# Causal attention: normalised probabilities in four buffers, their product on GpSimd, transposes at the end of a step

## The chip, the cores and the metric

The kernel runs on one core of a Trainium2 chip. The metric is the device time of one execution in microseconds (us), the median of several runs.

## The reference

The model takes 128 samples of 128 tokens with 64 features. It has five parts that add to h one after the other: a tokeniser, an attention with L1 distances, routed layers, causal attention and a mixture of eight experts. The change touches causal attention, which sees the layer norm of h:

```python
q = (x @ Wq + bq).reshape(b, t, h, e)
k = (x @ Wk + bk).reshape(b, t, h, e)
v = (x @ Wv + bv).reshape(b, t, h, e)
scores = jnp.einsum('bihe,bjhe->bhij', q, k) / jnp.sqrt(jnp.asarray(e, jnp.float32))
i = jnp.arange(t)[:, None]
j = jnp.arange(t)[None, :]
scores = jnp.where(j >= i, -jnp.inf, scores)
scores = jnp.where(i == 0, 0.0, scores)
att = jax.nn.softmax(scores, axis=-1)
att = jnp.where(i == 0, 0.0, att)
out = jnp.einsum('bhij,bjhe->bihe', att, v).reshape(b, t, h * e)
return out @ Wu + bu
```

There are 8 heads of 64 features. A token sees only earlier tokens, and the first token's attention is zero.

## The kernel before

Everything is 32-bit float. h stays in SBUF, with tokens on the partitions. Causal attention runs after the routed layers and before the experts. It takes one sample in a step, four samples (CG) in a group; `run` calls `step(n, slot, b)` with group n and b = 0 to 3, a few groups written out ahead of and behind a hardware loop of two groups. t = 4n + b is the sample of the step. `there` tells whether a sample exists. Each engine has such a `step` of its own, executes it strictly in the order in which it is written, and meets the others only through semaphores.

In step t the engines do the following.

- TensorE: the scores of sample t+2 into banks 2 and 3 (L1615); the eight transposes of the normalised probabilities of sample t into banks 4 and 5 (L1623); q and k of one pair of heads for four samples, six steps ahead, into banks 0 and 1 (L1638); in step 1 the transposes of the normalised input (L1646), in step 2 the output product of the group before (L1655), in step 3 its transposes (L1662); attend, v times the transposed probabilities of sample t, into bank 6 (L1671); in steps 1 and 3 v of two samples, again into banks 0 and 1 (L1682).
- VectorE: reciprocal of the row sums of sample t (L1507), the product of probabilities, reciprocal and `later`, a column that is 0 for the first token (L1509); in step 2 the copy of xT (L1515), in step 3 that of uT (L1520); the mask added to the scores of sample t+2 (L1525), their negated maximum (L1528); in steps 0 and 2 the copies of q and k with scale and bias (L1531, `QK_ON_VECTOR`); in step 3 the two additions to h (L1536, L1538). `layer_norm_start` stands in step 1, `layer_norm_end` and the addition of the output bias in step 3.
- ScalarE: the copy of attend's output of sample t-1 (L1568, outT); in steps 0 and 2 the copy of v (L1572); the exponentials of sample t+1, one for each head with its row sum (L1558), `EARLY` = 5 of them ahead of the copy of the transposed probabilities of sample t (L1581, prT) and of the q and k copies of steps 1 and 3 (L1585), the last 3 behind.
- GpSimd: one power for the layer norm in each group (L112), in a loop of its own.

Scores (`sc`), row sums (`tot`) and probabilities (`pr`) have two buffers each, prT has one. Who overwrites banks 0 and 1 waits for the copies of what was there: v waits for the q and k copies of its own step.

```python
pe.wait_ge(qk_kept[b], 2 * groups(n + 2 if b == 1 else n + 3))
```

## Time and profile before

| | |
|---|---|
| median of 3 runs | 5727.82 us (5720.6 to 5733.72) |
| profiled execution | 5738.94 us, its span 5737.2 us |
| TensorE busy | 5411.8 us (94%) |
| VectorE busy | 5246.7 us (91%) |
| ScalarE busy | 5091.1 us (89%) |
| GpSimd busy | 172.9 us (3%) |
| mean granted clock of TensorE | 0.988 |

Times are those of one profiled execution, counted from the start of its span. A span of an instruction may overlap the next one's on the same engine, since they are pipelined; so two starts that follow one another tell what an instruction takes of its engine. L1509 is line 1509 of the kernel. Causal attention's probabilities are made between 4675 and 5436 us. Idle time is given ahead of an instruction with what ended it.

### The profile page before, as it was taken

The numbers are of one execution on the slowest core, as the hardware profiler recorded it, in microseconds if no ns is written. First come the engines' busy times: TensorE is split into PE (matmuls) and PEld (weight loads), VectorE is DVE, ScalarE is ACT, GpSimd is POOL, SyncE is SP. The second block draws the span as 40 slices with busy tenths as digits, with TensorE's granted clock in tenths as the row PEclk, the third lists the DMA queues.
The fourth block names the chain that finished last, engine by engine and source line by source line (L and its number), as shares of the span: only waits on it lengthen the run. The fifth ranks groups of instructions, "written<-read, shape, count | busy, mean of one in ns | idle before, by whom it ended". The sixth has DMA issues, their size and how long they took to land. (4 is left out here: it accounts for less than half of the span.)

```text
span 5737.2 us, 133488 instructions
## 1 busy us (share of the span) xinstructions
PE 5411.8 (94%) x50198; PEld 2232.2 (39%) x50198; DVE 5246.7 (91%) x8804; ACT 5091.1 (89%) x7326; POOL 172.9 (3%) x173
## 2 busy tenths in 40 slices
PE   7979999999999999999999999999999879999878
PEld 3433333333333333333333333333333556666533
DVE  5879999999999999999999999999999769999786
ACT  2579999999999999999999999999999659999844
POOL 1100000000000000000000000000000210000020
PEclk9989999999999999999999999999999989999989
DMA  7912222222222222222222222222222100000000
GB/s 139 150 49 72 74 69 67 66 77 67 68 69 70 76 68 66 67 76 68 69 69 69 77 66 68 68 77 68 69 69 69 62 1 0 0 0 0 1 12 19
DMA packets 402341, 342.67 MB, mean 60 GB/s; under 512 B 64722, under 2 KB 373970, under 8 KB 383954
## 3 DMA queue, kind: packets, MB, share of 16 engines
q1 hardware_dynamic: 401362, 332.86, 22.9%
q8 instruction: 410, 6.72, 0.5%
q10 hardware_dynamic: 384, 1.57, 0.2%
q14 instruction: 185, 1.52, 0.1%
HBM read 181.14 MB, written 153.11 MB: 58 GB/s over the span
## 5 line engine op out<-in xcount | busy, mean ns | idle before, releaser
L1278 ACT ACTIVATE arena<-l_qs,l1w_nxh 128x1024 f32<-128x1024 f32 x3712 | 3897.8, 1140 | 99.5 <-PE banks L1298 96.1
L1298 PE MATMUL banks<-arena,l1w_window 128*32 128x512 f32 x32768 | 3599.5, 594 | 62.0 <-DVE arena L1234 31.3
L1234 DVE TENSOR_SCALAR arena<-l_qs,l1w_xT 128x1024 f32<-128x1024 f32 x4480 | 3084.0, 745 | 84.3 <-PE banks L1298 84.2
L1298 PEld LDWEIGHTS banks<-arena,l1w_window 128*32 128x32 f32 x32768 | 1023.2, 110 | 2493.0 <-issue 2190.1
L1558 ACT ACTIVATE ca_pr<-ca_sc,ca_nmax 128x128 f32<-128x128 f32 x1024 | 397.6, 399 | 4.7 <-DVE ca_nmax L1528 4.7
L1142 DVE SCALAR_TENSOR_TENSOR banks<-banks,l_xterm,l_terms 128x128 f32<-128x128 f32 x768 | 222.4, 350 | 0.0
L1160 DVE TENSOR_TENSOR l1w_a<-l1w_a,l_den 128x512 f32<-128x512 f32 x256 | 175.4, 685 | 44.3 <-issue 44.3
L1558 ACT ACTIVATION_READ_ACCUMULATOR ca_pr<-ca_sc,ca_nmax 128x1 f32 x1024 | 203.5, 199 | 0.0
L1623 PE MATMUL banks<-arena,ca_pr 128*128 128x128 f32 x1024 | 140.7, 280 | 60.8 <-DVE ca_pr L1509 60.7
L1166 DVE STREAM_TRANSPOSE l_aT<-l1w_a 128x512 f32<-128x512 f32 x256 | 180.2, 704 | 0.1
L1149 DVE TENSOR_REDUCE l_den<-l1w_a 128x4 f32<-128x516 f32 x256 | 174.9, 683 | 4.1 <-ACT l1w_a L1253 4.1
L1509 DVE SCALAR_TENSOR_TENSOR ca_pr<-ca_pr,arena,ca_tot 128x1024 f32<-128x1024 f32 x128 | 164.5, 1285 | 4.5
L1253 ACT ACTIVATE l1w_a<-banks 128x512 f32<-128x512 f32 x256 | 148.8, 581 | 18.2 <-DVE banks L1142 18.2
L1528 DVE TENSOR_REDUCE ca_nmax<-ca_sc 128x8 f32<-128x1024 f32 x128 | 156.2, 1220 | 4.4
L1525 DVE TENSOR_TENSOR ca_sc<-banks,arena 128x1024 f32<-128x1024 f32 x128 | 155.9, 1218 | 3.4 <-PE banks L1615 2.6
L1671 PE MATMUL banks<-ca_prT,ca_v 128*64 128x128 f32 x2048 | 138.5, 277 | 20.8 <-ACT ca_prT L1581 20.7
L1638 PE MATMUL banks<-ca_xT,arena 64*128 64x256 f32 x1024 | 149.8, 412 | 7.1 <-DVE ca_k L1531 3.8
L112 POOL TENSOR_TENSOR rt_ln_rstd<-rt_ln_var,rt_ln_minus_half 128x8 f32<-128x8 f32 x16 | 26.4, 1653 | 4213.6 <-DVE rt_ln_var L102 4213.6
L1133 DVE TENSOR_TENSOR l_v<-banks,l1w_bv 128x1024 f32<-128x1024 f32 x128 | 152.2, 1189 | 0.0
L1615 PEld LDWEIGHTS banks<-ca_k,ca_q 64*128 64x128 f32 x2048 | 131.7, 190 | 42.0 <-issue 41.6
L1615 PE MATMUL banks<-ca_k,ca_q 64*128 64x128 f32 x2048 | 144.3, 281 | 0.8 <-issue 0.8
L1623 PEld LDWEIGHTS banks<-arena,ca_pr 128*128 128x128 f32 x1024 | 110.4, 141 | 83.9 <-DVE ca_pr L1509 80.3
(268 smaller groups left out, 4369.7 us busy)
## 6 DMA issues: line engine op xcount, KB each, us to landing
l_bounce<-l1w_a SPq DMA_DIRECT2D x1024, 64.0 KB, 2.1
l_eT<-l_bounce SPq DMA_DIRECT2D x256, 256.0 KB, 3.2
l_by_query<-l_aT SPq DMA_DIRECT2D x1024, 64.0 KB, 2.5
l_aS<-l_by_query SPq DMA_DIRECT2D x64, 1024.0 KB, 4.9
arena<-tok_bounce SPq DMA_DIRECT2D x96, 128.0 KB, 7.3
l1w_xT<-l_x SPq DMA_DIRECT2D x128, 64.0 KB, 4.0
arena<-in_x_rows_dram SPq DMA_DIRECT2D x56, 128.0 KB, 4.7
tok_bounce<-tok_h SPq DMA_DIRECT2D x16, 257.0 KB, 3.8
```

What stands on the lines that cost most here:

```text
L1142: nc.vector.scalar_tensor_tensor(out=logits, in0=logits, scalar=xterm[:, bank, c:c + 1], in1=terms[:, c // 2], op0=ALU.subtract, op1=ALU.add)\
L1149: nc.vector.tensor_reduce(den[:, slot, :], a[:, slot, :, 0:T + 1], AX.X, ALU.add).then_inc(s.total, 1)
L1160: nc.vector.tensor_tensor(e, e, spread(den[:, slot, :], 2, T), ALU.mult).then_inc(s.norm, 1)
L1166: nc.vector.transpose(aT[:, slot].rearrange("p a (c k) -> p c a k", c=QUADS), a[:, slot, :, 0:T].rearrange("p c (a r) -> p c a r", r=32)). ...
L1234: nc.vector.tensor_scalar(tiles[:, m, c, :], qs[:, j, :], xT[:, j, 0, key:key + 1], 0.0, ALU.subtract, ALU.max).then_inc(s.tile_vector, 1)
L1278: nc.scalar.activation(tiles[:, m, c, :], qs[:, j, :], ACT.Abs, scale=0.5, bias=nxh[:, j, key:key + 1]).then_inc(s.tile_scalar, 1)
L1298: mm = nc.tensor.matmul(PS[32 * c:32 * c + 32, bank % 2, :], window[:, hh, BANK_QUADS - 1 - kq:BANK_QUADS - 1 - kq + 32], tiles[:, m, :, h ...
L1509: nc.vector.scalar_tensor_tensor(out=pr[:, e], in0=pr[:, e], scalar=later[:, 0:1], in1=spread(tot[:, e], 2, TOK), op0=ALU.mult, op1=ALU.mult)\
L1528: nc.vector.tensor_reduce(nmax[:, e], sc[:, e], AX.X, ALU.max, negate=True).then_inc(s.nmax, 1)
L1558: last = nc.scalar.activation(pr[:, e, c, :], sc[:, e, c, :], ACT.Exp, bias=nmax[:, e, c:c + 1], accum_out=tot[:, e, c:c + 1])
L1615: mm = nc.tensor.matmul(PS[:, 2 + a, hp * TOK:(hp + 1) * TOK], q[rows, kslot, hp, kb % 2, kb // 2, :], k[rows, kslot, hp, kb % 2, kb // 2, ...
L1623: mm = nc.tensor.transpose(PS[:, 4 + c // 4, (c % 4) * TOK:(c % 4 + 1) * TOK], pr[:, b % 2, c, :], ident[:])
```

## The change

The product of the probabilities moves from VectorE to GpSimd. VectorE now multiplies only the 128x8 reciprocals by `later` and raises a new semaphore, `inverse`; GpSimd multiplies the 128x1024 probabilities by them. `pr` gets four buffers. TensorE transposes the probabilities at the end of its step, and attend, the prT copy and the outT copy work one sample later than before; on ScalarE both copies now stand ahead of the exponentials, and the v copy ahead of both. The q and k copies of step 1 move from ScalarE to VectorE. On VectorE the maximum follows the q and k copies, and the first two operations of the layer norm are in step 0, its other three in step 1. GpSimd's power is in step 2, behind its product.

```diff
--- before.py
+++ after.py
@@ -89,11 +89,18 @@
 
 
 def layer_norm_start(dve, nc, n, src, b, s):
+    layer_norm_centre(dve, nc, n, src, b, s)
+    layer_norm_variance(dve, nc, n, b, s)
+
+
+def layer_norm_centre(dve, nc, n, src, b, s):
 
     nc.vector.tensor_reduce(b.sum[:], src, AX.X, ALU.add).then_inc(s.ln_sum, 1)
     dve.wait_ge(s.ln_sum, n + 1)
     nc.vector.scalar_tensor_tensor(out=b.xc[:], in0=spread(b.sum[:], 2, D), scalar=-1.0 / D, in1=src,
                                    op0=ALU.mult, op1=ALU.add).then_inc(s.ln_centred, 1)
+
+def layer_norm_variance(dve, nc, n, b, s):
     dve.wait_ge(s.ln_centred, n + 1)
     nc.vector.tensor_tensor(b.sq[:], b.xc[:], b.xc[:], ALU.mult).then_inc(s.ln_squared, 1)
     dve.wait_ge(s.ln_squared, n + 1)
@@ -1429,17 +1436,17 @@
         v = p.sb("v", [P, 2, CG, HEADS * D])
         sc = p.sb("sc", [P, 2, HEADS, TOK])
         nmax = p.sb("nmax", [P, 2, HEADS])
-        pr = p.sb("pr", [P, 2, HEADS, TOK])
+        pr = p.sb("pr", [P, CG, HEADS, TOK])
         tot = p.sb("tot", [P, 2, HEADS])
         prT = p.sb("prT", [P, HEADS, TOK])
         outT = p.sb("outT", [P, 2, HPAIRS, CG, TOK])
         uT = p.sb("uT", [P, CG, TOK])
         s = p.sems(LN_SEMS + "warm scaled bvT_psum bvT const_psum bu_row bias biased x_psum xT qk_psum v_psum scores "
-                   "masked nmax exp recip norm prT_psum prT o_psum outT uT_psum uT u_psum half_added added")
+                   "masked nmax exp recip inverse norm prT_psum prT o_psum outT uT_psum uT u_psum half_added added")
         qk_kept = [p.sem(f"qk_kept{b}") for b in range(CG)]
         v_kept = [p.sem(f"v_kept{m}") for m in range(2)]
         QK_AHEAD = CG + 2
-        QK_ON_VECTOR = (0, 2)
+        QK_ON_VECTOR = (0, 1, 2)
         EARLY = 5
 
         def run(eng, step):
@@ -1482,8 +1489,17 @@
             def _(pool):
                 nc.gpsimd.memset(ln.minus_half[:], -0.5).then_inc(s.half_set, 1)
                 pool.wait_ge(s.half_set, 1)
-                with pool.Fori(0, CGROUPS) as g:
-                    layer_norm_root(pool, nc, g, ln, s)
+
+                def step(n, slot, b):
+                    t = CG * n + b
+                    if there(t):
+                        e = b % 2
+                        pool.wait_ge(s.inverse, t + 1)
+                        nc.gpsimd.tensor_tensor(pr[:, b], pr[:, b], spread(tot[:, e], 2, TOK), ALU.mult).then_inc(s.norm, 1)
+                    if there(CG * (n + 3)) and b == 2:
+                        layer_norm_root(pool, nc, n + 3, ln, s)
+
+                run(pool, step)
 
             @block.vector
             def _(dve):
@@ -1506,9 +1522,7 @@
                         dve.wait_ge(s.exp, t + 1)
                         nc.vector.reciprocal(tot[:, e], tot[:, e]).then_inc(s.recip, 1)
                         dve.wait_ge(s.recip, t + 1)
-                        nc.vector.scalar_tensor_tensor(out=pr[:, e], in0=pr[:, e], scalar=later[:, 0:1],
-                                                       in1=spread(tot[:, e], 2, TOK), op0=ALU.mult, op1=ALU.mult)\
-                            .then_inc(s.norm, 1)
+                        nc.vector.tensor_scalar(tot[:, e], tot[:, e], later[:, 0:1], None, ALU.mult).then_inc(s.inverse, 1)
                     if there(CG * (n + 2)) and b == 2:
                         dve.wait_ge(s.x_psum, n + 3)
                         dve.wait_ge(s.v_psum, count(2 * (n + 1)))
@@ -1524,11 +1538,13 @@
                         dve.wait_ge(s.exp, count(t + 1))
                         nc.vector.tensor_tensor(sc[:, e], PS[:, 2:4, :].rearrange("p a (h t) -> p (a h) t", t=TOK),
                                                 spread(mask[:], 1, HEADS), ALU.add).then_inc(s.masked, 1)
-                        dve.wait_ge(s.masked, t + 3)
-                        nc.vector.tensor_reduce(nmax[:, e], sc[:, e], AX.X, ALU.max, negate=True).then_inc(s.nmax, 1)
                     if there(t + QK_AHEAD) and b in QK_ON_VECTOR:
                         for (dst, src, col), scale in zip(keep_qk(dve, n, slot, b), (D ** -0.5, 1.0)):
                             nc.vector.tensor_scalar(dst, src, scale, col, ALU.mult, ALU.add).then_inc(qk_kept[b], 1)
+                    if there(t + 2):
+                        e = b % 2
+                        dve.wait_ge(s.masked, t + 3)
+                        nc.vector.tensor_reduce(nmax[:, e], sc[:, e], AX.X, ALU.max, negate=True).then_inc(s.nmax, 1)
                     if there(CG * (n - 1)) and b == 3:
                         dve.wait_ge(s.u_psum, n)
                         uv = PS[:, 7, :].rearrange("p (a c w) -> p a c w", a=CG, c=2)
@@ -1536,8 +1552,10 @@
                         nc.vector.tensor_tensor(hg, hg, uv[:, :, 0, :], ALU.add).then_inc(s.half_added, 1)
                         dve.wait_ge(s.half_added, n)
                         nc.vector.tensor_tensor(hg, hg, uv[:, :, 1, :], ALU.add).then_inc(s.added, 1)
+                    if there(CG * (n + 3)) and b == 0:
+                        layer_norm_centre(dve, nc, n + 3, h[:, bass.ds(CG * (n + 3), CG), :], ln, s)
                     if there(CG * (n + 3)) and b == 1:
-                        layer_norm_start(dve, nc, n + 3, h[:, bass.ds(CG * (n + 3), CG), :], ln, s)
+                        layer_norm_variance(dve, nc, n + 3, ln, s)
                     if there(CG * (n + 3)) and b == 3:
                         dve.wait_ge(s.x_psum, n + 3)
                         layer_norm_end(dve, nc, n + 3, ln, s)
@@ -1555,31 +1573,31 @@
                 def exponentials(t, b, heads):
                     e = (b + 1) % 2
                     for c in heads:
-                        last = nc.scalar.activation(pr[:, e, c, :], sc[:, e, c, :], ACT.Exp, bias=nmax[:, e, c:c + 1],
+                        last = nc.scalar.activation(pr[:, (b + 1) % CG, c, :], sc[:, e, c, :], ACT.Exp, bias=nmax[:, e, c:c + 1],
                                                     accum_out=tot[:, e, c:c + 1])
                     return last
 
                 def step(n, slot, b):
                     t = CG * n + b
-                    if there(t - 1):
-                        oslot, ob = (slot, b - 1) if b else (1 - slot, CG - 1)
-                        act.wait_ge(s.o_psum, t)
-                        act.wait_ge(s.uT_psum, count(n - 1 if b else n - 2))
-                        nc.scalar.activation(outT[:, oslot, :, ob, :], PS[:, 6, :].rearrange("p (a t) -> p a t", t=TOK),
-                                             ACT.Copy).then_inc(s.outT, 1)
                     if there(CG * n) and b % 2 == 0:
                         act.wait_ge(s.v_psum, 2 * n + b // 2 + 1)
                         nc.scalar.activation(v[:, slot, b:b + 2, :], PS[:, 0:2, :], ACT.Copy).then_inc(v_kept[b // 2], 1)
+                    if there(t - 1):
+                        act.wait_ge(s.prT_psum, t)
+                        act.wait_ge(s.o_psum, count(t - 1))
+                        nc.scalar.activation(prT[:], PS[:, 4:6, :].rearrange("p a (h t) -> p (a h) t", t=TOK),
+                                             ACT.Copy).then_inc(s.prT, 1)
+                    if there(t - 2):
+                        oslot, ob = (slot, b - 2) if b > 1 else (1 - slot, b + 2)
+                        act.wait_ge(s.o_psum, t - 1)
+                        act.wait_ge(s.uT_psum, count(n - 1 if b > 1 else n - 2))
+                        nc.scalar.activation(outT[:, oslot, :, ob, :], PS[:, 6, :].rearrange("p (a t) -> p a t", t=TOK),
+                                             ACT.Copy).then_inc(s.outT, 1)
                     if there(t + 1):
                         act.wait_ge(s.nmax, t + 2)
-                        act.wait_ge(s.prT_psum, count(t))
+                        act.wait_ge(s.prT_psum, count(t - 2))
                         act.wait_ge(s.norm, count(t))
                         exponentials(t, b, range(0, EARLY))
-                    if there(t):
-                        act.wait_ge(s.prT_psum, t + 1)
-                        act.wait_ge(s.o_psum, t)
-                        nc.scalar.activation(prT[:], PS[:, 4:6, :].rearrange("p a (h t) -> p (a h) t", t=TOK),
-                                             ACT.Copy).then_inc(s.prT, 1)
                     if there(t + QK_AHEAD) and b not in QK_ON_VECTOR:
                         for (dst, src, col), scale in zip(keep_qk(act, n, slot, b), (D ** -0.5, 1.0)):
                             nc.scalar.activation(dst, src, ACT.Identity, bias=col, scale=scale).then_inc(qk_kept[b], 1)
@@ -1616,13 +1634,6 @@
                                                       q[rows, kslot, hp, kb % 2, kb // 2, :],
                                                       k[rows, kslot, hp, kb % 2, kb // 2, :], start=True, stop=True)
                         mm.then_inc(s.scores, 1)
-                    if there(t):
-                        pe.wait_ge(s.norm, t + 1)
-                        pe.wait_ge(s.prT, t)
-                        for c in range(HEADS):
-                            mm = nc.tensor.transpose(PS[:, 4 + c // 4, (c % 4) * TOK:(c % 4 + 1) * TOK], pr[:, b % 2, c, :],
-                                                     ident[:])
-                        mm.then_inc(s.prT_psum, 1)
                     if there(t + QK_AHEAD):
                         group, kslot, hp = qk_at(n, slot, b)
                         pe.wait_ge(s.xT, group + 1)
@@ -1661,15 +1672,16 @@
                         for m in range(CG):
                             mm = nc.tensor.transpose(PS[:, 7, m * TOK:(m + 1) * TOK], uT[:, m, :], ident[:])
                         mm.then_inc(s.u_psum, 1)
-                    if there(t):
-                        pe.wait_ge(s.prT, t + 1)
-                        if b % 2 == 0:
-                            pe.wait_ge(v_kept[b // 2], n + 1)
-                        pe.wait_ge(s.outT, t)
+                    if there(t - 1):
+                        vslot, vb = (slot, b - 1) if b else (1 - slot, CG - 1)
+                        pe.wait_ge(s.prT, t)
+                        if vb % 2 == 0:
+                            pe.wait_ge(v_kept[vb // 2], n + 1)
+                        pe.wait_ge(s.outT, count(t - 1))
                         for c in range(HEADS):
                             hp, a = c // 2, c % 2
                             mm = nc.tensor.matmul(PS[64 * a:64 * a + 64, 6, hp * TOK:(hp + 1) * TOK],
-                                                  v[:, slot, b, c * D:(c + 1) * D], prT[:, HEAD_ORDER.index(c), :],
+                                                  v[:, vslot, vb, c * D:(c + 1) * D], prT[:, HEAD_ORDER.index(c), :],
                                                   start=True, stop=True)
                         mm.then_inc(s.o_psum, 1)
                     if b % 2 and there(CG * (n if b == 1 else n + 1)):
@@ -1682,6 +1694,13 @@
                             mm = nc.tensor.matmul(PS[:, a, :], xT[rows, slot if b == 1 else 1 - slot, m, :], wv[rows, :],
                                                   start=True, stop=True)
                         mm.then_inc(s.v_psum, 1)
+                    if there(t):
+                        pe.wait_ge(s.norm, t + 1)
+                        pe.wait_ge(s.prT, t)
+                        for c in range(HEADS):
+                            mm = nc.tensor.transpose(PS[:, 4 + c // 4, (c % 4) * TOK:(c % 4 + 1) * TOK], pr[:, b, c, :],
+                                                     ident[:])
+                        mm.then_inc(s.prT_psum, 1)
 
                 run(pe, step)
         p.end()
```

## Rows read from the trace of the kernel before

**Rows 1.** Busy us by engine, granted clock, in a stretch of causal attention.
```profile
4900.00:5000.00 100.00, 90.06 (x902) 64.82 (x900) 93.23 (x130) 93.91 (x326) 4.03 (x4) 1.00 0.00 0
```

**Rows 2.** Tile of probabilities: duration in ns, min/median/max, first and last start.
```profile
L1509 DVE SCALAR_TENSOR_TENSOR ca_pr<-ca_pr,arena,ca_tot x128: 1283/1285/1289, 4680.4 to 5435.8; 128x1024 f32<-128x1024 f32 x128
```

**Rows 3.** Waits from 4696 to 5417 us: total, times, longest.
```profile
PE banks L1623 <- DVE ca_pr L1509: 56.6, 92, 0.7
...
PE banks L1671 <- ACT ca_prT L1581: 16.3, 32, 0.7
```

**Rows 4.** TensorE in order of time: start, duration, operation, count, idle before.
```profile
5005.00 1.94 PE L1655 MATMUL banks<-ca_outT,arena 128*64 128x512 f32 x8
5006.77 1.04 PE L1671 MATMUL banks<-ca_prT,ca_v 128*64 128x128 f32 x16
5007.74 1.16 PE L1615 MATMUL banks<-ca_k,ca_q 64*128 64x128 f32 x16
5008.83 1.09 PE L1623 MATMUL banks<-arena,ca_pr 128*128 128x128 f32 x8
5009.86 1.13 PE L1638 MATMUL banks<-ca_xT,arena 64*128 64x256 f32 x8
5010.92 0.66 PE L1662 MATMUL banks<-arena,ca_uT 128*128 128x128 f32 x4
5011.51 1.09 PE L1671 MATMUL banks<-ca_prT,ca_v 128*64 128x128 f32 x16
5012.53 1.13 PE L1682 MATMUL banks<-arena,ca_xT 64*128 64x512 f32 x4
5013.49 1.06 PE L1615 MATMUL banks<-ca_k,ca_q 64*128 64x128 f32 x16
...
5022.65 0.44 PE L1646 MATMUL banks<-arena,ca_ln_xn 128*128 128x128 f32 x2
...
5031.62 1.16 PE L1615 MATMUL banks<-ca_k,ca_q 64*128 64x128 f32 x16
```

**Rows 5.** ScalarE in order of time, the same group.
```profile
5007.86 0.60 ACT L1568 ACTIVATE ca_outT<-banks 128x512 f32<-128x512 f32 x1 [1.19 <-PE banks L1671]
5008.35 0.39 ACT L1558 ACTIVATE ca_pr<-ca_sc,ca_nmax 128x128 f32<-128x128 f32 x1
...
5010.28 1.00 ACT L1581 ACTIVATE ca_prT<-banks 128x1024 f32<-128x1024 f32 x1
5011.18 0.67 ACT L1585 ACTIVATE ca_q<-banks,arena 128x512 f32<-128x512 f32 x1
5011.75 0.68 ACT L1585 ACTIVATE ca_k<-banks,arena 128x512 f32<-128x512 f32 x1
```

**Rows 6.** VectorE in order of time, the same group and the next layer norm.
```profile
5003.11 1.21 DVE L1525 TENSOR_TENSOR ca_sc<-banks,arena 128x1024 f32<-128x1024 f32 x1
5004.36 1.22 DVE L1528 TENSOR_REDUCE ca_nmax<-ca_sc 128x8 f32<-128x1024 f32 x1
5005.49 0.74 DVE L1531 TENSOR_SCALAR ca_q<-banks,arena 128x512 f32<-128x512 f32 x1
5006.15 0.74 DVE L1531 TENSOR_SCALAR ca_k<-banks,arena 128x512 f32<-128x512 f32 x1
5006.81 0.19 DVE L1507 RECIPROCAL ca_tot<-ca_tot 128x8 f32<-128x8 f32 x1
...
5022.81 0.41 DVE L93 TENSOR_REDUCE ca_ln_sum<-h 128x4 f32 x1
5023.26 0.43 DVE L95 SCALAR_TENSOR_TENSOR ca_ln_xc<-ca_ln_sum,h 128x256 f32<-128x256 f32 x1
```

**Rows 7.** GpSimd and VectorE at once in the expert stage; GpSimd's largest operations.
```profile
5513.44 2.37 POOL L1791 TENSOR_TENSOR h<-h,ex_ln_xn 128x1024 f32 x1 [14.20 <-DVE ex_ln_xn L107]
...
5513.49 1.28 DVE L1886 TENSOR_TENSOR ex_scaled_hid<-ex_hid,banks 128x512 f32<-128x512 f32 x2 [0.25 <-ACT ex_hid L1917]
...
L207 POOL TENSOR_TENSOR rtw_wr<-rtw_wr,rtw_ws 128x2064 f32<-128x2064 f32 x2 | 8.3, 4183 | 0.0
```

## Prediction

> **What bounds the kernel now.** I read the busy shares by stretch first. Between 4900 and 5000 us, inside causal attention, ScalarE is busy 93.9, VectorE 93.2 and TensorE 90.1 of 100 us, at a granted clock of 1.00 (the 2.4 GHz level) [rows 1]. No engine is alone the bound: a change here pays only as far as it shortens the way round all three. GpSimd is busy 4 us. The changed function is this stage only. Its 128 normalisations of the probabilities begin between 4680.4 and 5435.8 us and take 1285 ns each, which steady groups of four samples cover 31 times [rows 2].
>
> Then the waits. In the steady stretch of 721 us TensorE idles 56.6 us for VectorE's normalised probabilities and 16.3 us for ScalarE's copy of the transposed ones [rows 3]: 72.9 us. Third, the order of time on each engine, read as differences of starts, since neighbouring spans overlap. Scores to scores one group later: 5031.62 - 5007.74 = 23.88 us a group [rows 4]. TensorE's own work back to back: scores 1.09, transposes of probabilities 1.03, one q/k pair 1.06, attend 1.02, each four times; v 0.96 twice; output product 1.77; its transposes 0.59; layer-norm transposes 0.37 (span 0.44 less the usual overlap) [rows 4]: 4.36 + 4.12 + 4.24 + 4.08 + 1.92 + 1.77 + 0.59 + 0.37 = 21.45. The rest, 2.43 us a group, is the idle time above (72.9 over 30.2 groups is 2.41), so both views agree.
>
> **The change part by part.** I number steps b = 0 to 3 of a group and count from TensorE's start of step 0.
>
> *VectorE.* Gone: four products of 1285 ns, 1.20 net of overlap, 4.8 us a group [rows 2]. Added: four 128x8 scalings of the reciprocal. The trace has none of that form; below stands nearly nothing (0.1, hidden in the pipeline), above the 0.2 of the reciprocal of the same tile [rows 6]. I take 0.10 until the next operation starts and 0.17 to its result. The q and k copies of step 1 come over from ScalarE: 0.66 + 0.66. The maximum no longer follows the mask directly in steps 0 to 2; the start-to-start 1.25 becomes the 1.13 which the maximum shows ahead of an independent operation [rows 6]. Layer norm is the same work, split over steps 0 and 1. Sum: about 4 us less, so VectorE falls from 93% to about 83% busy.
>
> *ScalarE.* It loses the two copies of step 1, 0.57 each [rows 5], 1.14 us a group, and no exponential. The copy of transposed probabilities (0.90) and of the attend output (0.49) now stand ahead of five exponentials (1.93) [rows 5].
>
> *GpSimd.* The product 128x1024 f32 with a broadcast row sum. The nearest row is an addition of the same size, 2.37 us; the upper end is 4.18, that of a 128x2064 operation with a broadcast operand [rows 7]; the lower is nothing beneath VectorE's own 1285 ns [rows 2]. I take 2.37, because size decides in both rows. What it hides behind (times from the chain below): product 1 starts when VectorE has its step-1 scaling, 5.52 + 0.24 + 0.17 + 0.05 = 5.98, and is wanted by the transposes at 8.44 + 0.96 = 9.40, so 3.37 us with its hand-over is free. Product 0 starts at -0.4, since ScalarE ends its step 3 about one us before the next group, and is wanted at 1.09 + 1.06 + 1.02 = 3.17; 3.5 is free. Queued behind the product on GpSimd is only the layer-norm root, wanted a step later. With four buffers the exponentials wait for transposes three samples back, long done.
>
> Does it disturb VectorE? While the addition ran from 5513.44 to 5515.81, VectorE did two 128x512 operations with one operand in PSUM and one in SBUF in 1.28 us, and the addition kept 2.37 [rows 7]. The mask, the q/k copies and the output copy are of the kind with at most one SBUF operand, so I cost contention at nothing. Centring, square, scaling and bias of the layer norm have two SBUF operands; the first two start at 5.2 and 9.4, the others behind everything in step 3, and all lie outside the products (-0.4 to 2.0, 6.0 to 8.4, and likewise in steps 2 and 3). The Trainium skill (SBUF — State Buffer, Who interferes with whom) speaks against such a move: a VectorE instruction with two SBUF inputs and a GpSimd instruction that reads SBUF exclude one another for the whole instruction. By that rule the sum stays as it is where products and layer norm don't meet, but were all four layer-norm operations held for a whole product, VectorE would have 19.3 + 9.5 = 28.8 us in a group and the stage would lose some 150 us.
>
> *TensorE.* No work added; transposes go last, attend works on the sample before. ScalarE's copies now have the next scores and q/k pair (2.15 us) as cover: transposes end 0.06 after the next start, hand over 0.05 (5006.77 + 1.04 to 5007.86 [rows 4, 5]), copies 0.90 and 0.60: attend is released at 1.65 and TensorE reaches it at 2.15. That hides the 16.3 us, and the late product the 56.6 us, of rows 3. If nothing were late, the group would be 21.45.
>
> Late next are the two v products, as they overwrite the banks of the q/k pair of their own step and so wait for its copies.
>
> *First, step 1.* Step 0 and its scores: 1.09 + 0.06 hand-over and drain = 1.15. VectorE: mask 1.13, q 0.66, k 0.66, maximum 1.13, sum 0.45, centring 0.34 (0.43 less overlap) = 5.52; reciprocal 0.24, scaling 0.10, mask 1.13, q 0.66, k to its end 0.74, hand-over 0.05 [rows 6] = 8.44. TensorE would be at v at 4.20 + 1.09 + 1.06 + 0.37 + 1.02 = 7.74. It waits 0.70; step 2 starts at 8.44 + 0.96 + 1.03 = 10.43.
>
> *Step 2* is TensorE's own 1.09 + 1.06 + 1.77 + 1.02 + 1.03 = 5.97: step 3 starts at 16.40.
>
> *Second, step 3.* ScalarE waits for the transposes until 16.51, then 0.90, 0.49, five exponentials 1.93, q 0.57, k to its end 0.68, hand-over 0.05 [rows 5] = 21.13. TensorE would be at v at 16.40 + 1.09 + 1.06 + 0.59 + 1.02 = 20.16. It waits 0.97; then 0.96 + 1.03: the next group starts at 23.12.
>
> So 23.12 for 23.88, 0.76 less, times 31 is 23.6 us. At the end of the stage the last product lies open: 2.37 for 1.28, and a dependent scaling 0.2, +1.3 once. Sum: -22.3, 5738.9 to 5716.6 for a run like the profiled one. That run was 11.1 above the median of 5727.8, so the median comes to 5705.5, 0.39% less. A measurement of this kernel can tell some 0.2% (11.5 us) from no change, which is 0.37 us a group.
>
> **The rivals.**
>
> *Both or one of the waits for v is absent* (chance 0.15). It needs the copies 0.7 and 1.0 us a group sooner than my chain. For it: the two chains are sums of ten small terms. Against: every term is a row of steady state. Without the second, 1.73 a group, 5727.8 - 53.6 + 1.3 = 5675; without either 2.43 a group, 5654.
>
> *A third hand-over eats the gain* (0.17). Attend has 0.5 us of slack behind ScalarE's two copies, the scores of step 1 about 0.5 ahead of VectorE's mask. If ScalarE comes to the copies of a step 1.2 us late, as it has v copies in front in steps 0 and 2, the 0.76 is gone: 5729. For it: ScalarE still has 21.1 us of spans in 23.1 (93.9% of 23.88, less two copies of 0.68). Against: it loses 1.14 us of time.
>
> *GpSimd becomes the bound* (0.13), the slower side. The place is step 1: a product longer than 3.37 us delays the transposes by the excess. It cancels the gain at 4.13 and makes the kernel 0.2% slower from about 4.4. At 5 us, the group takes 24.75: 5727.8 + 27 + 4 = 5759. For it: an operand read with stride zero along the row is a form the trace doesn't have on GpSimd. Against: both rows scale with elements, and the addition of this size needs 2.37.
>
> *The work freed on VectorE wasn't on the path* would be seen as no change; against it stands that TensorE's largest wait, 56.6 us, is for just that product. It is in the 0.17.
>
> **How the numbers follow.** Forecast 0.55, with its own range 5690 to 5717 (0.3 us a group on either side is 9, and the three runs before span 13). With 0.15 on the faster side from 5654 to 5675, 0.17 around 5729 and 0.13 above 5739, a range of 5668 to 5732 leaves out about 2 in 10. Faster: 0.51 from the forecast, 0.15 from the first rival, 0.01 from the second, 0.67. Within 0.2%: 0.04, 0.15 of the second and 0.01 of the third, 0.20. Slower: 0.12 of the third and 0.01 of the second, 0.13.
>
> **What would show it.** In steady state: a group of 23.1 us; GpSimd near 45% busy (4 x 2.37 + 1.0), its product 2.3 to 2.5 us; VectorE near 83% (93.2% of 23.88, less 5.14, plus 1.48 and 0.68, over 23.12), ScalarE 91%, TensorE 93%; no wait of the transposes for the normalised tile; TensorE waiting for the k copy of VectorE ahead of v in step 1, about 0.7, and for ScalarE's in step 3, about 1.0. The prediction is wrong if the product takes over 3.4 us, if layer norm or the maximum grows beside it, or if TensorE waits ahead of attend.

## The result and the profile after

The changed kernel takes 5711.3 us, the median of 9 runs (5705.32 to 5720.23); the kernel before, beside it, 5732.18 (9 runs, 5720.6 to 5740.96). The ratio is 0.9964, with a 95% interval from 0.9955 to 0.9972: faster by 0.36%, where 0.39% and 5705.5 us were forecast. The profiled execution took 5707.84 us with a span of 5706.1, 31.1 shorter than that of before. Of these, 9.9 us lie ahead of the stage that was changed: its first scores start at 4660.55 for 4670.48. They are no part of the change; the other 21.2 lie behind that point. The medians, of nine runs each, differ by 20.9 us.

Busy shares by stretch, the answer to [rows 1]:

```profile
4900.00:5000.00 100.00, 89.96 (x926) 64.28 (x925) 80.13 (x142) 92.66 (x329) 36.12 (x21) 1.00 0.00 0
```

VectorE falls from 93.2 to 80.1, GpSimd rises from 4.0 to 36.1, TensorE stays at 90.0, at the same clock. A shorter stage with an equal share means less work in a group, as will be seen. The product on GpSimd, for [rows 2] (durations min/median/max):

```profile
L1498 POOL TENSOR_TENSOR ca_pr<-ca_pr,ca_tot x128: 1897/1898/1899, 4671.9 to 5402.7; 128x1024 f32<-128x1024 f32 x128
```

It takes 1.90 us, always. The waits between 4696 and 5400 us, for [rows 3] (total, times, longest):

```profile
DVE ca_sc L1539 <- PE banks L1633: 102.4, 91, 3.3
...
PE banks L1694 <- DVE ca_k L1543: 33.0, 30, 1.2
PE banks L1694 <- ACT ca_k L1603: 31.6, 29, 1.1
...
PE banks L1683 <- ACT ca_outT L1594: 2.9, 4, 1.3
```

Neither wait of [rows 3] is left: TensorE waits for no product and, but for 2.9 us, for no copy of ScalarE ahead of attend. It waits ahead of v (L1694), 33.0 us for VectorE's k copy and 31.6 for ScalarE's. TensorE in order of time over one group, for [rows 4]; step 0 starts at 5020.41:

```profile
5020.41 1.16 PE L1633 MATMUL banks<-ca_k,ca_q 64*128 64x128 f32 x16
5021.41 1.03 PE L1649 MATMUL banks<-ca_xT,arena 64*128 64x256 f32 x8
5022.37 1.09 PE L1683 MATMUL banks<-ca_prT,ca_v 128*64 128x128 f32 x16
...
5024.41 1.16 PE L1633 MATMUL banks<-ca_k,ca_q 64*128 64x128 f32 x16
...
5026.74 1.09 PE L1683 MATMUL banks<-ca_prT,ca_v 128*64 128x128 f32 x16
5028.98 1.13 PE L1694 MATMUL banks<-arena,ca_xT 64*128 64x512 f32 x4 [1.15 <-DVE ca_k L1543]
5030.04 1.09 PE L1701 MATMUL banks<-arena,ca_pr 128*128 128x128 f32 x8
5031.07 1.16 PE L1633 MATMUL banks<-ca_k,ca_q 64*128 64x128 f32 x16
5032.06 1.03 PE L1649 MATMUL banks<-ca_xT,arena 64*128 64x256 f32 x8
...
5036.79 1.16 PE L1633 MATMUL banks<-ca_k,ca_q 64*128 64x128 f32 x16
...
5041.52 1.13 PE L1694 MATMUL banks<-arena,ca_xT 64*128 64x512 f32 x4 [1.09 <-ACT ca_k L1603]
5042.57 1.09 PE L1701 MATMUL banks<-arena,ca_pr 128*128 128x128 f32 x8
5043.60 1.16 PE L1633 MATMUL banks<-ca_k,ca_q 64*128 64x128 f32 x16
```

A group is 23.19 us (5043.60 - 5020.41), forecast 23.12. The waits ahead of v are 1.15 and 1.09; step 2 (5031.07 to 5036.79) has none. VectorE in the same group, for [rows 6]:

```profile
5021.62 1.23 DVE L1539 TENSOR_TENSOR ca_sc<-banks,arena 128x1024 f32<-128x1024 f32 x1 [1.69 <-PE banks L1633]
...
5025.99 0.20 DVE L1523 RECIPROCAL ca_tot<-ca_tot 128x8 f32<-128x8 f32 x1
5026.22 0.23 DVE L1525 TENSOR_SCALAR ca_tot<-ca_tot,arena 128x8 f32<-128x8 f32 x1
5026.39 1.23 DVE L1539 TENSOR_TENSOR ca_sc<-banks,arena 128x1024 f32<-128x1024 f32 x1
...
5028.19 0.74 DVE L1543 TENSOR_SCALAR ca_k<-banks,arena 128x512 f32<-128x512 f32 x1
...
5031.32 0.42 DVE L1529 COPY ca_xT<-banks 128x256 f32<-128x256 f32 x1
```

The mask of step 0 starts 1.21 after the scores, having waited for them. From there VectorE works without a gap to the k copy of step 1 (5028.19 + 0.74), 0.05 ahead of v, and on to xT (5031.32). The product of step 1 runs beside it from 5026.53 to 5028.43, and the mask at 5026.39 keeps its 1.23.

### The profile page after: what moved, and what is told of

Read it like the earlier page. It is cut to its first block and busy times, and to the rows that moved or that the text cites. A ratio compares the mean times of both kernels' runs of the same rounds, so it can differ in the third digit from the quotient of the medians.

```text
span 5706.1 us, 133684 instructions
## 1 busy us (share of the span) xinstructions
PE 5382.8 (94%) x50178; PEld 2212.1 (39%) x50198; DVE 5140.5 (90%) x8868; ACT 5058.2 (89%) x7262; POOL 414.4 (7%) x301
## 3 DMA queue, kind: packets, MB, share of 16 engines
q1 hardware_dynamic: 401362, 332.86, 23.1%
q8 instruction: 410, 6.72, 0.5%
## 5 line engine op out<-in xcount | busy, mean ns | idle before, releaser
L1498 POOL TENSOR_TENSOR ca_pr<-ca_pr,ca_tot 128x1024 f32<-128x1024 f32 x128 | 242.9, 1898 | 471.2 <-DVE ca_tot L1525 471.2
L1588 ACT ACTIVATE ca_prT<-banks 128x1024 f32<-128x1024 f32 x128 | 130.7, 1021 | 38.7 <-PE banks L1701 37.0
L1694 PE MATMUL banks<-arena,ca_xT 64*128 64x512 f32 x256 | 73.2, 649 | 71.2 <-ACT ca_k L1603 36.6
```

Of the source, the lines that this page charges most:

```text
L1498: nc.gpsimd.tensor_tensor(pr[:, b], pr[:, b], spread(tot[:, e], 2, TOK), ALU.mult).then_inc(s.norm, 1)
```

## The experiments

All times are medians. A ratio is to the kernel before, run on the same chip; for the changed kernel it is 0.9964. Groups are read as above. Lists of waits give total, times and longest between 4700 and 5380 us. Diffs are against the changed kernel where nothing else is said, and `...` stands for lines left out.

**1 to 4: the two waits ahead of v.**

```diff
+                    if there(t + QK_AHEAD) and b == 1:
+                        for (dst, src, col), scale in zip(keep_qk(dve, n, slot, b), (D ** -0.5, 1.0)):
+                            nc.vector.tensor_scalar(dst, src, scale, col, ALU.mult, ALU.add).then_inc(qk_kept[b], 1)
                     if there(t + 2):
                         e = b % 2
                         dve.wait_ge(s.scores, t + 3)
...
-                    if there(t + QK_AHEAD) and b in QK_ON_VECTOR:
+                    if there(t + QK_AHEAD) and b in QK_ON_VECTOR and b != 1:
```

> On top of the changed kernel, VectorE does its q and k copies of step 1 ahead of that step's mask and not behind it. Theory of the two chains: TensorE's wait ahead of v in step 1 (1.15 us a group) goes, since the copies are done 1.14 us sooner; the wait for ScalarE's k copy in step 3 (1.09) stays. Group 22.0 to 22.2 us for 23.18, about 5677 us. Rival, ScalarE is the bound (92% busy, copies at the head of its step): the wait only turns into one for prT or outT, group 22.9 to 23.2, 5702 to 5711 us.

Measured: 5712.8 us, ratio 0.9964 (0.9950 to 0.9977). The group is 23.25. No gain, so the theory missed. The waits:

```profile
PE banks L1697 <- ACT ca_k L1606: 31.6, 29, 1.1
...
PE banks L1652 <- DVE ca_xT L1529: 23.2, 28, 0.8
```

The wait for VectorE's copy is gone and one of 0.83 a group has come at the q/k pair of step 2, which waits for xT:

```profile
5009.41 1.16 PE L1636 MATMUL banks<-ca_k,ca_q 64*128 64x128 f32 x16
5011.40 1.13 PE L1652 MATMUL banks<-ca_xT,arena 64*128 64x256 f32 x8 [0.83 <-DVE ca_xT L1529]
```

It isn't ScalarE, the rival, that took its place. The chain through VectorE does not end at v: everything that VectorE does in steps 0 and 1 stands ahead of the copy of xT in step 2, and the order of this work doesn't change when xT is copied. Experiments 4 and 8 test this. In the changed kernel xT is 0.3 us early (5031.32 + 0.42 to the pair at 5032.06), which is why it can't be seen there.

```diff
-                        exponentials(t, b, range(0, EARLY))
+                        exponentials(t, b, range(0, 2 if b == 3 else EARLY))
...
-                        exponentials(t, b, range(EARLY, HEADS)).then_inc(s.exp, 1)
+                        exponentials(t, b, range(2 if b == 3 else EARLY, HEADS)).then_inc(s.exp, 1)
```

> On top of the changed kernel, in step 3 alone ScalarE does two exponentials ahead of its q and k copies and not five. Theory of the two chains: the k copy ends 1.16 us sooner, TensorE's wait ahead of v in step 3 (1.09 us a group) goes, the one in step 1 stays. Group 22.1 us, about 5677 us. Rival, ScalarE is the bound: no work leaves ScalarE, so the group stays at 23.0 to 23.2, 5705 to 5711 us.

Measured: 5676.8 us, ratio 0.9898 (0.9882 to 0.9913), group 22.09. The time is as forecast by the chain; ScalarE has no less to do, so its amount of work was not the bound. In the list of waits TensorE's longest for another engine are now these:

```profile
PE banks L1694 <- DVE ca_k L1543: 12.9, 30, 0.5
PE banks L1683 <- ACT ca_outT L1594: 10.9, 34, 1.7
```

The one for ScalarE's k copy is no longer among them. The one for VectorE's was to stay at 1.15 and is 0.46, but v of step 1 still starts 8.61 after step 0 (8.57 in the changed kernel): the chain through VectorE is as long, and TensorE, which now takes 4.55 for step 0 and not 4.00, comes to v later.

> Both edits together. Theory of the two chains: they lie one behind the other in a group, so both savings add up, until TensorE's own work (20.9 us a group) or ScalarE's (about 21.1) is the limit: group 21.1 to 21.6, 5648 to 5663 us. Rival, ScalarE is the bound: no better than the better one of the two alone.

Measured, with both diffs: 5691.4 us, ratio 0.9933 (0.9919 to 0.9946), group 22.67. The theory's number (5648 to 5663) is missed. The rival's is met by the letter, no better than the second edit alone, but it is worse than that edit, and TensorE waits little for ScalarE. Its waits show why:

```profile
PE banks L1652 <- DVE ca_xT L1529: 23.1, 28, 0.8
...
DVE ca_q L1537 <- PE banks L1652: 17.5, 30, 0.7
```

TensorE waits 23.1 us for xT, and VectorE itself waits 17.5 us for the q/k pair of step 1, as its copies now stand ahead of the mask. That idle time lies in the chain to xT, and the gain ahead of v doesn't reach past it.

```diff
-                    if there(CG * (n + 3)) and b == 0:
-                        layer_norm_centre(dve, nc, n + 3, h[:, bass.ds(CG * (n + 3), CG), :], ln, s)
                     if there(CG * (n + 3)) and b == 1:
-                        layer_norm_variance(dve, nc, n + 3, ln, s)
+                        layer_norm_start(dve, nc, n + 3, h[:, bass.ds(CG * (n + 3), CG), :], ln, s)
```

> On top of the changed kernel, the layer norm's sum and centring go back from step 0 to step 1, behind the maximum, so that this part of the change is undone. Theory of the two chains: they stood in the chain from the scores of step 0 to the k copy of step 1 with 0.78 us, so the wait ahead of v in step 1 falls from 1.15 to about 0.4: group 22.4, about 5687 us, and the split costs time in the changed kernel. Rival, the split relieves step 1 and the way to the scores of step 2: group 23.2 or longer, 5711 us or more.

Measured: 5713.4 us, ratio 0.9965 (0.9951 to 0.9978), group 23.17. The theory (22.4) missed, and the rival's number came for another reason than the rival's. The wait ahead of v does fall, to 0.39 a group, and again one for xT comes in, 0.48:

```profile
PE banks L1692 <- DVE ca_k L1543: 11.7, 30, 0.5
...
PE banks L1647 <- DVE ca_xT L1529: 13.5, 28, 0.5
```

The split of the layer norm neither gives nor costs, since both halves lie ahead of xT in either order.

**5 to 8: the product's engine and length, VectorE beside GpSimd, and xT.**

```diff
-                        nc.vector.tensor_scalar(tot[:, e], tot[:, e], later[:, 0:1], None, ALU.mult).then_inc(s.inverse, 1)
+                        nc.vector.scalar_tensor_tensor(out=pr[:, b], in0=pr[:, b], scalar=later[:, 0:1],
+                                                       in1=spread(tot[:, e], 2, TOK), op0=ALU.mult, op1=ALU.mult)\
+                            .then_inc(s.norm, 1)
```

GpSimd's product is left out.

> The changed kernel with the product of the probabilities back on VectorE, in one operation with the column for the first token; the order of all engines and the four buffers stay. Theory, VectorE's work of steps 0 and 1 lies in the chain from the scores of step 0 to xT in step 2: the product of step 0 fits ahead of the scores, that of step 1 adds 1.0 us to the chain and that of step 2 some more ahead of xT (1.1 less 0.3 of slack): group 24.2 to 25.2 us, 5743 to 5775 us, slower than the kernel before. Rival, the later transposes are what gained, and VectorE has room (81% busy): group 23.2 to 23.5, 5711 to 5720 us.

Measured: 5782.9 us, ratio 1.0098 (1.0081 to 1.0115), somewhat more than forecast. In the group shown, of 25.12, both stops of the chain are late, by 2.18 and 0.63:

```profile
5010.59 1.13 PE L1692 MATMUL banks<-arena,ca_xT 64*128 64x512 f32 x4 [2.18 <-DVE ca_k L1541]
...
5014.47 1.13 PE L1647 MATMUL banks<-ca_xT,arena 64*128 64x256 f32 x8 [0.63 <-DVE ca_xT L1527]
```

That is within the forecast of 24.2 to 25.2, but only 13 of 27 groups between 4700 and 5380 us are of this kind. In the other 14 the same wait of 2.18 is followed by slower transposes, as here:

```profile
5060.82 1.71 PE L1692 MATMUL banks<-arena,ca_xT 64*128 64x512 f32 x4 [2.18 <-DVE ca_k L1541]
5062.47 1.97 PE L1699 MATMUL banks<-arena,ca_pr 128*128 128x128 f32 x8
```

The mean granted clock from 5061 to 5065.5 us is 0.62 (1.00 from 5011 to 5016), no wait for xT is left, and the group is 25.8. The mean group is 25.45, which gives the measured time: 31 x 2.26 is 70 us more than the changed kernel. The forecast had nothing for the clock.

The new order with the product on VectorE is slower than the kernel before. This run keeps the copies of step 1 on VectorE; the new order with the product on VectorE and these copies on ScalarE was not run, so whether the order pays without GpSimd is not shown.

```diff
...
+                        pool.wait_ge(s.spared, 1 * t + 0)
+                        nc.gpsimd.tensor_tensor(spare[:], pr[:, b], spread(tot[:, e], 2, TOK), ALU.mult).then_inc(s.spared, 1)
                         nc.gpsimd.tensor_tensor(pr[:, b], pr[:, b], spread(tot[:, e], 2, TOK), ALU.mult).then_inc(s.norm, 1)
```

> The changed kernel, with GpSimd forming each product twice, first into a spare tile, so that the normalised tile is there after 3.85 us and not 1.90. By the trace of the changed kernel a product may take 3.3 us in step 0 and 3.5 in step 1 before the transposes wait. Theory of the chains: the excess in step 0 is taken up by the wait ahead of v in step 1, that of step 1 adds 0.4 us to the group: 23.6 us, about 5723 us. Rival, GpSimd is already the bound or near it: twice the product costs 1.9 us a step or several us a group, 5770 us or more. Second rival, there is more slack: no change.

Measured: 5724.3 us, ratio 0.9991 (0.9982 to 1.0001), group 23.48. The price came about as forecast (0.3 a group for 0.4). Both products together take 3.75 us. The wait of 0.35 in step 0 is taken up ahead of v, where 0.73 is left of 1.15; that of step 1 (0.22 shown) is what the group pays:

```profile
5012.79 1.09 PE L1704 MATMUL banks<-arena,ca_pr 128*128 128x128 f32 x8 [0.35 <-POOL ca_pr L1501]
...
5017.96 1.13 PE L1697 MATMUL banks<-arena,ca_xT 64*128 64x512 f32 x4 [0.73 <-DVE ca_k L1546]
5019.32 1.09 PE L1704 MATMUL banks<-arena,ca_pr 128*128 128x128 f32 x8 [0.22 <-POOL ca_pr L1501]
```

The expectation left out that the longer product reaches the layer norm's square, which takes 0.59 for 0.42 (the medians of 32); the next experiment is on this.

```diff
+                    if there(CG * (n + 3)) and b == 1:
+                        layer_norm_variance(dve, nc, n + 3, ln, s)
                     if there(t + QK_AHEAD) and b in QK_ON_VECTOR:
...
-                    if there(CG * (n + 3)) and b == 1:
-                        layer_norm_variance(dve, nc, n + 3, ln, s)
```

> The changed kernel with the layer norm's square, sum of squares and scaling moved ahead of the q and k copies of step 1, right behind the mask, so that a VectorE operation with two SBUF inputs (the square, 0.42 us) becomes due while GpSimd's product runs (its last 0.6 us or so). If the two exclude one another, the square starts only when the product ends, or takes longer by the rest of it; if not, it follows the mask at once and takes 0.42. The chain up to xT is the same work in another order, but v waits 1.0 us longer: some 5720 to 5740 us.

Measured, one execution: 5802.0 us, far above. The product, and then the square:

```profile
4999.69 1.90 POOL L1498 TENSOR_TENSOR ca_pr<-ca_pr,ca_tot 128x1024 f32<-128x1024 f32 x1 [4.62 <-DVE ca_tot L1525]
```

```profile
5000.69 1.18 DVE L105 TENSOR_TENSOR ca_ln_sq<-ca_ln_xc 128x256 f32<-128x256 f32 x1
```

The product holds its 1.90 us, to 5001.59; the square, 0.42 everywhere in the changed kernel, is stretched to 1.18 (the median of 32) and ends 0.28 behind it. So the product held the square until its end, but for the square's first 0.14, and the one that came second paid. That is what the Trainium skill (SBUF — State Buffer, Who interferes with whom) says of a VectorE instruction with two SBUF inputs beside a GpSimd one that reads SBUF; the trace agrees. It also shows that the forecast was right to ask where products and layer norm lie, for in the changed kernel they don't meet (centring ends at 5026.08, the product runs from 5026.53 to 5028.43, the square starts at 5029.97). The rest of the loss is TensorE's clock. After 2.99 us of waiting ahead of v it does:

```profile
5003.99 1.20 PE L1694 MATMUL banks<-arena,ca_xT 64*128 64x512 f32 x4 [2.99 <-DVE ca_k L1545]
5005.12 1.97 PE L1701 MATMUL banks<-arena,ca_pr 128*128 128x128 f32 x8
5007.01 1.77 PE L1633 MATMUL banks<-ca_k,ca_q 64*128 64x128 f32 x16
```

```profile
5004.00:5009.00 5.00, 5.00 (x32) 3.82 (x34) 1.89 (x5) 2.90 (x6) 2.86 (x2) 0.66 0.00 0
5009.00:5020.00 11.00, 9.91 (x95) 6.51 (x92) 8.74 (x15) 9.17 (x36) 2.13 (x2) 1.00 0.00 0
```

The transposes take 1.97 for 1.09 and the scores 1.77 for 1.16, at a mean granted clock of 0.66 (a stretch partly at the 1.2 GHz level), then 1.00 again. This group is 26.6 us (the masks of step 1 start at 4999.55 and 5026.14). Of its 3.4 us more, 1.8 is the longer wait and 1.5 the slower transposes and scores. The transposes are slowed like this in 18 of 26 groups between 4700 and 5380 us; in the other 8 they take 1.09 behind the same wait, and a group 25.03, the wait's 1.84 more than 23.19. The mean is 26.15, and 31 x 2.96 is 92 us, about the measured difference of 91. So some 57 us are the wait and 35 the clock.

The diff of experiment 8 is that of 1 and 2 together, and xT:

```diff
-                    if there(CG * (n + 2)) and b == 2:
-                        dve.wait_ge(s.x_psum, n + 3)
...
                         nc.vector.tensor_reduce(nmax[:, e], sc[:, e], AX.X, ALU.max, negate=True).then_inc(s.nmax, 1)
+                    if there(CG * (n + 2)) and b == 1:
+                        dve.wait_ge(s.x_psum, n + 3)
```

> On top of both earlier copies (VectorE's of step 1 ahead of the mask, ScalarE's of step 3 behind two exponentials), VectorE copies xT in step 1, behind the maximum and ahead of the rest of the layer norm, and not in step 2. Theory as mended by the first runs: the chain from the scores of step 0 does not end at v of step 1 but at the q/k pair of step 2, which waits for xT behind everything VectorE does in steps 0 and 1 (0.83 us a group with both copies early). With xT ahead of the variance (1.0 us) that wait goes too: group 21.4 to 21.7 us, about 5655 to 5665 us, below the 5677 of ScalarE's edit alone. Rival, ScalarE (21.1 us of work) or another hand-over takes its place at once: 22.1 us or more, 5677 us or more.

Measured: 5660.7 us, ratio 0.9883 (0.9867 to 0.9900), group 21.57. It beats both kernels, and confirms the chain to xT: only the place of that copy differs from experiment 3, and the group is 1.1 shorter. What remains of TensorE's waits is small and belongs to ScalarE, whose v copy comes first in step 0:

```profile
5019.81 1.14 PE L1652 MATMUL banks<-ca_xT,arena 64*128 64x256 f32 x8
5021.20 1.09 PE L1686 MATMUL banks<-ca_prT,ca_v 128*64 128x128 f32 x16 [0.25 <-ACT ca_outT L1597]
```

**9 to 12: parts of the change, a longer product, all copies on VectorE.** Experiment 9 is the kernel before with GpSimd's product (as in the change, into its two buffers) and VectorE's scaling.

> The kernel before, with one part of the change alone: the product on GpSimd and the scaling of the reciprocals on VectorE; transposes, attend, copies and two buffers stay where they were. Theory: in the order of before TensorE already waits about 0.6 us in three of four steps for the product, and the new way (scaling 0.23, hand-over, 1.90) is 0.9 us longer than 1.28, in every step: group 26.5 to 27.5 us for 23.88, 5810 to 5840 us. Rival, VectorE (93% busy) was the bound and 4.8 us less on it pay by themselves: at or below 5729 us.

Measured: 5820.0 us, ratio 1.0152 (1.0135 to 1.0169), group 26.52, the lower end of the forecast: the transposes, which stand in the middle of the step, now wait for GpSimd, about 1.6 in three of four steps.

```profile
PE banks L1630 <- POOL ca_pr L1491: 121.9, 77, 1.6
```

```diff
-        QK_ON_VECTOR = (0, 1, 2)
+        QK_ON_VECTOR = (0, 2)
```

> The changed kernel with one part undone: the q and k copies of step 1 back on ScalarE. Theory: VectorE's chain of steps 0 and 1 loses 1.3 us and stops deciding, but ScalarE's k copy of step 1 now stands behind two copies and five exponentials, as in step 3, and holds v by about 1.2 us; ScalarE's work becomes 22.2 us. The one replaces the other: group 23.0 to 23.5 us, 5706 to 5721 us. Rival, the move is what made the change pay: 23.9 us or more, 5729 us or more.

Measured: 5734.2 us, ratio 1.0001 (0.9992 to 1.0011), group 23.9, the rival's number. ScalarE's copies hold v of step 1 by 1.85, not 1.2:

```profile
5009.35 1.13 PE L1694 MATMUL banks<-arena,ca_xT 64*128 64x512 f32 x4 [1.09 <-ACT ca_k L1603]
...
5020.72 1.13 PE L1694 MATMUL banks<-arena,ca_xT 64*128 64x512 f32 x4 [1.85 <-ACT ca_k L1603]
```

I had counted from the end of the transposes (5015.5), but ScalarE came to their copy only at 5016.10, held up by a v copy, the copies of step 0 and eight exponentials. So without this move the other parts of the change gain nothing. Experiment 11 adds a second product into the spare tile.

> GpSimd forms each product three times, 5.75 us until the tile is there. This is the slower rival of the prediction at its price. The rule given there was the group plus the excess over the slack of step 1: 23.2 + 5.75 - 3.5 = 25.5 us, 5783 us; with the excess of step 0 (5.75 - 3.3 = 2.4), which the wait of 1.15 ahead of v takes up only in part, up to 26.8, 5823 us. If GpSimd were simply hidden, 5711.

Measured: 5853.6 us, ratio 1.0204 (1.0187 to 1.0221), group 27.30: slower than both rules. The transposes wait 2.67, 0.59 and 1.41 in steps 0 to 2, and the wait ahead of v falls from 1.15 to 0.39: 3.9 of the 4.1 us more. The queue of GpSimd is not the reason, though it is busy 515.5 of the 600 us from 4700: ahead of the products of steps 0 to 2 it is idle for 1.16, 0.82 and 1.47, waiting for VectorE's scaled sums. Two things were missing from the rules. Step 2 has a slack too: its three products start 0.39 after the step and take 5.73, the transposes are wanted after 4.8, and that is its 1.41. And GpSimd is so long at work that the layer norm meets it:

```profile
5002.67 1.90 POOL L1503 TENSOR_TENSOR ca_pr<-ca_pr,ca_tot 128x1024 f32<-128x1024 f32 x1
5003.37 1.48 DVE L114 TENSOR_TENSOR ca_ln_xn<-ca_ln_xc,ca_ln_rstd 128x256 f32<-128x256 f32 x1
...
5023.31 1.90 POOL L1503 TENSOR_TENSOR ca_pr<-ca_pr,ca_tot 128x1024 f32<-128x1024 f32 x1
5024.10 1.13 DVE L1530 TENSOR_SCALAR ca_tot<-ca_tot,arena 128x8 f32<-128x8 f32 x1
```

The layer norm's last product takes 1.48 for 0.42 and ends 0.28 behind GpSimd's, as the square did in experiment 7; centring (0.70) and square (0.96) end 0.27 behind theirs. It stands ahead of the scaling of step 0, whose product starts at -0.06 and not at -0.4. Even the scaling of 128x8 sums, with one tile as input and the column `later`, takes 1.13 for 0.23 and ends with the product; the masks keep their 1.23. In experiment 12 all copies go to VectorE, those of steps 1 and 3 ahead of the mask, with xT as in experiment 8:

```diff
-        QK_ON_VECTOR = (0, 1, 2)
+        QK_ON_VECTOR = (0, 1, 2, 3)
...
```

> The changed kernel with all q and k copies on VectorE, those of steps 1 and 3 ahead of the mask, and xT copied in step 1 behind the maximum. ScalarE has 20.0 us of work and VectorE 20.7. Theory: no copy stands behind exponentials any longer, and TensorE's own 20.9 us is the limit with about 0.4 us of hand-overs, group 21.2 to 21.5, 5650 to 5659 us, below the 5661 of the best so far. Rival, VectorE's chain is now too long, since it must still wait 1.2 us for the scores of step 0: 22 us or more, 5674 us or more.

Measured: 5680.3 us, ratio 0.9906 (0.9889 to 0.9922), group 22.10, the rival's number. Its wait of 1.2 us for the scores of step 0 is gone, though. VectorE scales for step 0 only behind all of step 3, 1.8 us after TensorE has begun step 0 (5005.41) and not 0.7 ahead of it, so the product and the transposes of step 0 are late:

```profile
5007.23 0.23 DVE L1525 TENSOR_SCALAR ca_tot<-ca_tot,arena 128x8 f32<-128x8 f32 x1
...
5009.50 1.09 PE L1704 MATMUL banks<-arena,ca_pr 128*128 128x128 f32 x8 [1.03 <-POOL ca_pr L1498]
```

## Why the prediction came out, step by step

- *The old waits.* Transposes last and the product elsewhere were to hide both waits of [rows 3]: right, none of the 56.6 us is left. No part alone gives the gain: the product moved alone 5820, all but the product 5783, all but the copies of step 1 5734, everything 5711. The order alone, with neither the product nor the copies moved, was not run.
- *The product.* Taken as 2.37 from an addition; it is 1.90. The term was 0.47 too long and cost nothing in the sum, as it lay within the slack. The slack itself, 3.4 to 3.5, is what experiment 6 confirms. GpSimd's busy share is 36, not 45. VectorE's is 80 for 83, TensorE's 90 for 93, ScalarE's 93 for 91.
- *TensorE's own work.* Summed as 21.45 from [rows 4]; now it is 23.19 - 2.24 = 20.95. A q/k pair takes 0.97 from start to start for 1.06, the scores 1.00 for 1.09, v 1.06 for 0.96. Step 2 is 5.72, not 5.97. The prediction took these times over from another order of the same work. Experiment 5, with the new order and no product on GpSimd, has 0.96 and 1.06 for pair and v too, experiment 9, with the old order and the product on GpSimd, 1.07 and 0.97: they go with the order. Why is not shown.
- *The first wait.* Forecast 0.70, measured 1.15. VectorE's chain is 8.57 for 8.44: the scaling takes 0.17 to the next start and not 0.10, and the mask starts 0.06 later. The larger part, 0.32, is TensorE's shorter work: it only waits longer for the same chain.
- *The second wait.* Forecast 0.97, measured 1.09. The path from the start of step 3 to v is 4.73 in both (5036.79 to 5041.52).
- *The sum.* Measured 23.19 for 23.12, in three terms: to the start of step 2 10.66 for 10.43 (the chain 0.13, v 0.10), step 2 5.72 for 5.97, from there 6.81 for 6.72 (v again). The mechanism was right, but that the sum is so close is in part luck, since the terms cancel: had step 2 been as summed, the group would be 23.44 and the gain 0.44 a group for 0.76. The ends of the stage: from the first scores to the first cast of the expert stage (5449.3 and 5419.1) it is 20.3 shorter, where 31 groups of 0.69 give 21.4, so the ends cost 1.1 for 1.3.
- *The step that failed* is "late next are the two v products" as the end of the first chain. It runs on over xT to the q/k pair of step 2, with 0.3 us to spare. Nothing of the forecast time hung on it, but a price of the first rival did. Without the second wait alone it said 5675, and experiment 2 gave 5677. Without either it said 5654: experiment 3 gave 5691, and it took xT as well to reach 5661.
- *The slower rival.* GpSimd at 5 us was priced at the excess over the slack of step 1. At 5.75 the same rule gives 25.5 and the chip 27.3: the rule left out the slacks of steps 0 and 2 and the layer norm that a longer product meets (experiment 11). It did not matter at 1.90.
- *Contention.* Costed at nothing by place, right by the places: masks, copies and layer norm take as long as before to 0.02 us. Experiment 7 shows the price where they meet, 0.76 us for one square, about a third of the 2.37 that the prediction set for each operation, as the product was half done.

That the profiled run of after starts the stage 9.9 us earlier stays without a cause; no part of the change runs there. The profiled runs of all experiments start it between 4658.3 and 4669.2 us, whatever their stage is like, so 9.9 is of the size of the differences between executions.

## What to carry to other kernels

When three engines are each busy over 90%, sum the chain from one engine's hand-over to the next through the whole period, and go on behind the first wait that you find: the same engine's queue may hold a second stop a few tenths later, and taking the first away then gives nothing. The product moved to a slower engine paid here only with the order around it changed so that its length lies in slack, and with the right engine copying in step 1. On top of the change, three exponentials moved behind a copy that another engine waits for were worth more (0.66%) than the whole change (0.36%).

## What the hardware showed that I had not expected

- A 128x1024 product with a row sum read at stride zero takes GpSimd 1.90 us, an addition of two full tiles 2.37 [rows 7]. The Trainium skill (GPSIMD Engine Reference, Elementwise — side-by-side cycle accounting) gives about 2.6 cycles an element for two inputs, which at 1.2 GHz would be 2.2 us, an estimate from that page; the addition took 0.15 more and the product 0.3 less, so the measurement decides. Whether it is the stride or the operation that makes the product shorter is not shown.
- A VectorE operation that meets GpSimd's product is stretched in its own span (0.42 to 1.18 us in experiment 7) and shows no wait in the list of waits. In experiment 11 this holds too for a scaling of 128x8 sums (0.23 to 1.13), but not for the masks, which read one of their two tiles from PSUM (1.23).
- TensorE's granted clock does not follow from the wait ahead alone. Read from how long the transposes behind the wait take, it fell behind waits of 3.0 us (experiment 7) in 18 of 26 groups, behind waits of 2.18 (experiment 5) in 14 of 27, and in the changed kernel, behind 1.15, in none. A group in which it fell is 1.6 us longer in experiment 7 and 0.7 in experiment 5. What decides between two groups with the same wait is not shown.
